# Layer 0 of a two-layer gated decoder rebuilt: four heads scored at once on row quarters, two transpose banks, routing one batch later

## The chip, the cores and the metric

The kernel runs on one core of a Trainium2 chip. The metric is the device time in microseconds (us) of one execution. TensorE is written PE in the profile (its weight loads PEld), VectorE is DVE, ScalarE is ACT, GpSimd is POOL and the queue of SyncE, which only issues transfers, is SP.

## The reference, cut to what matters

Eight batches of 256 rows by 256 columns go through two layers. Only the first layer's attention and routing concern this change. In float32:

```python
# layer 0, attention: 16 heads of 16 columns, chunks of 64 positions
xn = layernorm(x)
q, k, v = xn @ Wq + bq, ctx @ Wk + bk, ctx @ Wv + bv
scores = einsum('bqhd,bkhd->bhqk', q, k) * hd ** -0.5
mask = pos[None, :] < ((pos // 64 + 1) * 64)[:, None]      # a row sees the keys of its own chunk and of those before
attn = softmax(where(mask, scores, -1e9))
x = x + tanh(g_xattn[0]) * (einsum('bhqk,bkhd->bqhd', attn, v).reshape(b, s, d) @ Wo + bo)
# layer 0, ffn: 8 experts, each row goes to its best 2
xn = rms_norm(layernorm(x)) * norm_scale
top2, idx = top_k(xn @ w_router.T, 2);  weights = softmax(top2)
x = x + tanh(g_ffn[0]) * (sum_k weights_k * expert(idx_k, xn) + layernorm(x))
```

Layer 1 is a second attention (16 heads of 64 columns) and a second mixture, and is the longer part of the kernel.

## The kernel before, in words

The program has three phases. Phase A does layer 0's attention and routing, phase B the experts of layer 0, phase C the whole of layer 1. The change touches phase A, the order of two weight arrays in `laid_out`, and how the first four PSUM banks are declared.

Phase A handles one batch after the other: batch 0 is written out, batches 1 to 6 are a hardware loop, batch 7 and the rest of its work ("batch 8", `heads=False`) are written out again. A batch has 16 steps `s`, one for each head, and each engine has its own program text for a step; semaphores couple them. There is no scheduler: the order is that of the text. In a step:

- PE computes the scores of head `s` (`scores`, L873 and L874) into one of four PSUM banks, `S_BANK[s % 4]`. All 128 rows of the array are used, although a head has only 16 columns: the moving operand `kT` holds eight heads on 128 partitions, and the stationary operand `qz` is the projected query times a mask that is zero outside the head. Rows 64 to 127 of the result see one more chunk of keys, in a product of its own that uses only half of the array's columns (L874).
- DVE takes the negated row maxima of the two query tiles (L684, L685), ACT the exponentials with them as bias and the sums of the rows as a second result (L508), and ACT masks the query for the head four steps on (`masked_q`, L488).
- PE transposes the probabilities of the head three steps back, three blocks of 128 by 128, into the one bank `T_BANK` (L856 to L858); DVE copies them to `pT` (L693). After four heads PE multiplies them with the values, four heads side by side on the array's column quarters (`values`, L890), into `O_BANK`, and ACT copies the result to `oT` (L522).
- Into the steps the table `SCHED_A` puts other products ("jobs"), each into the bank of its family: `proj` (transposed input xT, queries and keys qk0, qk1, L797, values v0, v1, L804) in bank 6 for this batch or the next; `post` (inverse row sums rT, their spread bc0, bc1, output projection wo0, wo1, L818, transposed expert rows x2T, router rt, ranks of the choices) in bank 7 for the batch before.

```python
SCHED_A = [(1, "proj", "qk1", 0), (5, "proj", "v1", 0), (7, "proj", "xT", 1), (10, "proj", "qk0", 1),
           (13, "proj", "v0", 1), (3, "post", "rT", -1), (4, "post", "bc0", -1), (5, "post", "bc1", -1),
           (6, "post", "wo0", -1), (7, "post", "wo1", -1), (10, "post", "x2T", -1), (12, "post", "rt", -1),
           (14, "post", "rank", -1)]
```

DVE also normalises the next batch's input, makes the expert rows `xs` and their scaled copy `xt`, and picks the two experts of each row in chains of tiny operations. POOL takes the inverse square roots, adds the bias row, and scatters the expert rows to `rows_in` in HBM (L406). SP loads, after the inputs, the expert weights `w_up` and `w_dn` (12 MB), and each time that v1 is done it loads the next batch's context `cT`, in the same queue. qk0 of a batch waits for that batch's `cT`.

## Time and profile before

| | |
|---|---|
| median of 3 runs | 1290.13 us (1288.23 to 1293.77) |
| the profiled execution | 1291.47 us, span 1289.7 us |
| PE busy | 1173.9 us, 91% |
| DVE busy | 738.9 us, 57% |
| ACT busy | 525.5 us, 41% |
| POOL busy | 164.5 us, 13% |
| phase A | first scores at 27.33 us, last exponential done at 367.4 us |
| from there to phase B's first product | to 412.30 us |

Busy is the share of time in which at least one instruction of the engine runs. Records of one engine overlap (a matmul's record holds its way through the array), so what one instruction costs its engine is read from start to start of neighbours, not from its length. A matmul of 32-bit floats gives two records (a transpose gives one).

### The profile page before, as it was taken

How to read it: one execution, taken by the hardware profiler on the slowest of the kernel's cores; microseconds unless marked ns; L12 is line 12 of the kernel's file. 1: busy time of each engine (PE TensorE's matmuls, PEld its weight loads, DVE VectorE, ACT ScalarE, POOL GpSimd, SP SyncE). 2: the span in 40 equal slices, each digit the busy share in tenths (PEclk: the TensorE clock that was granted, in tenths of full speed). 3: DMA queues.
4: the chain of work that ended last, by engine and by line, in shares of the span. 5: the costliest groups of instructions: out<-in, count | busy, mean ns of one | idle time of the engine just before them, and what ended most of it. 6: DMA issues, size and time to landing. Idle time of an engine off the chain costs nothing. (4 is left out here: it accounts for less than half of the span.)

```text
span 1289.7 us, 24492 instructions
## 1 busy us (share of the span) xinstructions
PE 1173.9 (91%) x7722; PEld 893.4 (69%) x7723; DVE 738.9 (57%) x1817; ACT 525.5 (41%) x1721; POOL 164.5 (13%) x244
## 2 busy tenths in 40 slices
PE   3799999999972999999938999999999999999996
PEld 2577777777741566666627777878788887888775
DVE  2456666656643222222256767777786767777654
ACT  2556555665520222222235444344443534343321
POOL 2012212221222000000054020010101001000000
PEclk9899999999975999999969999999999999999998
DMA  8600000000003111111160000010100001000000
GB/s 260 254 9 17 20 12 24 24 17 8 17 17 124 48 49 41 48 45 45 37 204 11 16 18 9 2 33 0 33 0 22 10 0 33 0 9 1 10 2 15
DMA packets 38863, 49.80 MB, mean 39 GB/s; under 512 B 6528, under 2 KB 33536, under 8 KB 38816
## 3 DMA queue, kind: packets, MB, share of 16 engines
q1 hardware_dynamic: 34352, 40.28, 9.6%
q0 software_dynamic: 3120, 8.52, 2.0%
q10 hardware_dynamic: 1344, 0.40, 0.2%
q8 instruction: 27, 0.44, 0.1%
q14 instruction: 20, 0.16, 0.0%
HBM read 36.60 MB, written 12.58 MB: 38 GB/s over the span
## 5 line engine op out<-in xcount | busy, mean ns | idle before, releaser
L1378 ACT ACTIVATE prob<-bank,nmax 128x256 f32<-128x256 f32 x256 | 119.8, 476 | 141.9 <-DVE nmax L1622 141.9
L508 ACT ACTIVATE prob<-bank,nmax 128x128 f32<-128x128 f32 (+1 forms) x256 | 105.6, 418 | 123.3 <-DVE nmax L685 123.2
L1058 PE MATMUL bank<-w_up,xgT 128*128 x312 | 142.5, 600 | 0.8 <-ACT xgT L1004 0.8
L873 PE MATMUL bank<-kT,qz 128*128 128x64 f32 (+1 forms) x512 | 122.9, 322 | 0.0
L1031 DVE TENSOR_TENSOR hh<-bank,sg 128x512 f32<-128x512 f32 x39 | 27.0, 691 | 140.2 <-ACT sg L1010 140.2
L1058 PEld LDWEIGHTS bank<-w_up,xgT 128*128 128x128 f32 x312 | 57.0, 193 | 58.4 <-issue 58.4
L684 DVE TENSOR_REDUCE nmax<-bank 128x1 f32<-128x128 f32 x128 | 36.9, 288 | 100.2 <-PE bank L874 99.8
L1628 DVE COPY wv<-bank 128x512 f32<-128x512 f32 x128 | 87.5, 683 | 9.5 <-PE bank L1767 8.4
L1622 DVE TENSOR_REDUCE nmax<-bank 128x2 f32<-128x512 f32 x128 | 81.9, 682 | 17.5 <-PE bank L1778 16.2
L873 PEld LDWEIGHTS bank<-kT,qz 128*128 128x128 f32 x512 | 78.2, 189 | 15.7 <-issue 6.0
L1767 PE MATMUL bank<-ident,prob 128*128 128x128 f32 x512 | 84.3, 287 | 2.8 <-DVE wv L1628 2.8
L874 PE MATMUL bank<-kT,qz 128*64 128x64 f32 x512 | 84.2, 246 | 0.0
L1767 PEld LDWEIGHTS bank<-ident,prob 128*128 128x128 f32 x512 | 53.9, 141 | 36.5 <-issue 20.2
L1010 ACT ACTIVATE sg<-bank 128x512 f32<-128x512 f32 x39 | 23.3, 597 | 136.9 <-PE bank L1058 136.9
L874 PEld LDWEIGHTS bank<-kT,qz 128*64 128x64 f32 x512 | 48.9, 134 | 37.4 <-issue 28.8
L1070 PE MATMUL bank<-w_dn,hT 128*128 x312 | 73.9, 380 | 0.9 <-DVE hT L1038 0.9
L693 DVE COPY pT<-bank 128x384 f32<-128x384 f32 x128 | 70.2, 549 | 2.1 <-PE bank L858 2.1
L1791 PE MATMUL bank<-wv,V 128*64 128x256 f32 x512 | 69.4, 392 | 0.0
L1353 ACT ACTIVATE pre<-pre 128x256 f32<-128x256 f32 x64 | 26.7, 418 | 96.5 <-DVEq L1578 96.5
L488 ACT ACTIVATE qz<-qT,head_mask 128x256 f32<-128x256 f32 x128 | 64.2, 504 | 0.1
L1533 DVE TENSOR_TENSOR qk_lo<-bank,qk_hi 128x512 fp32r<-128x512 f32 x64 | 44.2, 690 | 30.9 <-ACT qk_hi L1336 29.4
L1749 PE MATMUL bank<-wd,hT 128*128 128x256 f32 x256 | 59.5, 387 | 2.4 <-DVE hT L1512 2.4
(296 smaller groups left out, 2811.9 us busy)
## 6 DMA issues: line engine op xcount, KB each, us to landing
w_up<-w_upT SPq DMA_DIRECT2D x8, 1024.0 KB, 14.2
xg<-rows_in SPq DMA_DIRECT2D x39, 128.0 KB, 2.0
rows_out<-yy SPq DMA_DIRECT2D x39, 128.0 KB, 1.7
w_dn<-w_downT SPq DMA_DIRECT2D x8, 512.0 KB, 12.2
cT<-ctxT SPq DMA_DIRECT2D x8, 256.0 KB, 2.7
cT_raw<-ctxT SPq DMA_DIRECT2D x8, 256.0 KB, 2.7
out<-ob SPq DMA_DIRECT2D x8, 256.0 KB, 2.2
x_all<-x SPq DMA_DIRECT2D x1, 1792.0 KB, 12.2
```

The source lines that it names most:

```text
L488: act.mul(qz[:, h % 8, :], qT[:, h // 8, :], head_mask[:, h % 8:h % 8 + 1]).then_inc(qz_ready, 1)
L508: ins = act.activation(prob[:, s % 4, c0:c1], S_BANK[s % 4][:, c0:c1], ACT.Exp, bias=nmax[:, s % 4, t:t + 1], accum_out=den[:, t, s:s + 1])
L693: dve.tensor_copy(pT[:, hb, :], T_BANK[:, 0:384]).then_inc(pT_taken, 1)
L873: mm(o[:, o0:o1 - CHUNK], q[:, q0:q0 + P], k[:, 0:keys - CHUNK], start=True, stop=True)
L874: ins = mm(o[CHUNK:P, o1 - CHUNK:o1], q[:, q0 + CHUNK:q0 + P], k[:, keys - CHUNK:keys], start=True, stop=True)
L1058: ins = pe.matmul(o[:], xgT[:, u, c * P:c * P + P], w_up[:, bass.ds(e * (DC * 2 * HID) + (c * 2 * HID + half * HID), HID)], start=c == 0, ...
L1070: ins = pe.matmul(Y_BANK[:, 0:D], hT[:, u, c * P:c * P + P], w_dn[:, bass.ds(e * (HC * D) + c * D, D)], start=c == 0, stop=c == HC - 1)
L1378: ins = act.activation(prob[:, s % 4, t * S:t * S + S], S_BANK[s % 2][:, t * S:t * S + S], ACT.Exp, bias=nmax[:, s % 4, t:t + 1], accum_ou ...
L1622: dve.tensor_reduce(nmax[:, (s + h) % 4, :], S_BANK[h][:].rearrange("p (t k) -> p t k", t=TT), AX.X, ALU.max, negate=True).then_inc(nmax_r ...
L1628: dve.tensor_copy(pT[:, (s - 2) % NPT1, :], T_BANK[:]).then_inc(pT_taken, 1)
L1767: ins = pe.transpose(o[:, kt * S + t * P:kt * S + t * P + P], p[:, t * S + kt * P:t * S + kt * P + P], ident[:])
L1791: ins = mm(O_BANK[HD1 * j:HD1 * j + HD1, 0:S], V[:, g // 2 % 2, kt, g % 2 * P + HD1 * j:g % 2 * P + HD1 * j + HD1], pT[:, (2 * g + j) % NP ...
```

## The change

1. Scores: a group of four heads at once. The masked query `qz` is made once for each projection, in two forms: form 0 keeps the even heads of 16 partitions, form 1 the odd ones. A row quarter of the array (32 partitions) then holds one head and 16 zero rows, and four heads lie on the four quarters. There are 16 products for a group (before, 16 for four heads too), each 32 rows by 64 columns, in the order of four heads, then chunk, then query tile; they go to the four banks of `heads_bank`. The weights' columns in `laid_out` are put in the order of the heads that this gives.
2. A group's scores wait for all exponentials of the group before, since all four banks are written. One reduction takes the maxima of two heads.
3. Transposes go to two banks in turn (4 and 5); ACT copies the first two heads of a group and DVE the last two. `O_BANK` becomes bank 6, which the proj jobs and x2T share, so each of them waits for `oT`'s copy of the last values. Bank 7 holds post and the router's jobs.
4. v0 and v1 become one job of twice the width. ACT makes `qz` in the consumption of qk0 and qk1 (two operations in place of `qT`), and the 16 `masked_q` of a batch are gone.
5. DVE's statistics of x move to batch 0, its normalising and `xt` to POOL, whose two roots are shorter. Expert rows and routing of a batch run two batches behind (`b - 2`) instead of one, so the loop covers batches 2 to 6 and two batches without heads follow (8 and 9).

The core of the diff:

```diff
+PE_A = [(1, "proj", "qk1", 0), (1, "post", "rT", -1), (2, "post", "bc0", -1), (3, "turn2", "x2T", -2),
+        (4, "post", "bc1", -1), (5, "proj", "v", 0), (6, "route", "rt", -2), (8, "route", "rank", -2),
+        (9, "proj", "xT", 1), (10, "post", "wo0", -1), (13, "proj", "qk0", 1), (14, "post", "wo1", -1)]
...
-                    act.activation(qT[:, c, :], r[:, 0:S], ACT.Identity, bias=bqk[:, 0, c:c + 1])
+                    for a in range(2):
+                        act.activation(qz[:, c, a, :], r[:, 0:S], ACT.Identity, bias=bqm[:, c, a:a + 1],
+                                       scale=turn_mask[:, a:a + 1])
...
-                act.mul(qz[:, h % 8, :], qT[:, h // 8, :], head_mask[:, h % 8:h % 8 + 1]).then_inc(qz_ready, 1)
...
+                        for n in range(2):
+                            act.wait_ge(nmax_ready, G * 2 + n + 1)
+                            for h in (g * G0 + 2 * n, g * G0 + 2 * n + 1):
+                                weigh(h, 0)
+                                weigh(h, 1).then_inc(probs_ready, 1)
+                            if n == 0 and g == 0:
+                                consume(fam["proj"], "qk1", b)
+                            if n == 0 and g == 3 and front:
+                                consume(fam["proj"], "qk0", b + 1)
...
-                        dve.tensor_reduce(nmax[:, s % 4, 0:1], sc[:, 0:P], AX.X, ALU.max, negate=True)
+                        for j in (0, 2):
+                            dve.tensor_reduce(nm[:, 0, j:j + 2], heads_bank[:, j:j + 2, 0:P], AX.X, ALU.max, negate=True)
+                            dve.tensor_reduce(nm[:, 1, j:j + 2], heads_bank[:, j:j + 2, P:3 * P], AX.X, ALU.max,
+                                              negate=True).then_inc(nmax_ready, 1)
...
                 for t, (o0, o1) in enumerate(((0, P), (P, 3 * P))):
-                    mm(o[:, o0:o1 - CHUNK], q[:, q0:q0 + P], k[:, 0:keys - CHUNK], start=True, stop=True)
-                    ins = mm(o[CHUNK:P, o1 - CHUNK:o1], q[:, q0 + CHUNK:q0 + P], k[:, keys - CHUNK:keys], start=True, stop=True)
+                    for n in range(2):
+                        seen, q0 = o1 - o0 - CHUNK + n * CHUNK, t * P + n * CHUNK
+                        for j in range(G0):
+                            rows = slice(SLOT0 * j, SLOT0 * j + SLOT0)
+                            ins = mm(S_BANK[j][CHUNK * n:CHUNK * n + CHUNK, o0:o0 + seen], qz[rows, c, a, q0:q0 + CHUNK],
+                                     kT[rows, c, 0:seen], start=True, stop=True)
...
+                    if s % G0 == 0:
+                        if turned:
+                            turn(b, g, 0)
+                            turn(b, g, 1)
+                        if heads:
+                            scores(b, g)
+                        if s >= 8 and heads or s < 8 and post:
+                            values(b, g, heads, tail, front)
+                        if turned:
+                            turn(b, g, 2)
+                            turn(b, g, 3)
+                    for f, job, bt in due(PE_A, s, b, post, heads, front, tail):
+                        fill(fam[f], job, bt, G - 1 if f == "proj" and (later(b) or g >= 2) else None)
```

PE inside the loop, one head of the kernel before (the scores' four products, then the transposes of the head three steps back), and what it waits for:

```order
L873 MATMUL bank<-kT,qz 128x64 [waits probs_ready,qz_ready]
L874 MATMUL bank<-kT,qz 64x64
L873 MATMUL bank<-kT,qz 128x192
L874 MATMUL bank<-kT,qz 64x64
L852 REGISTER_ALU
L856 MATMUL bank<-ident,prob 128x128 [waits pT_taken,probs_ready]
L857 MATMUL bank<-ident,prob 128x128
L858 MATMUL bank<-ident,prob 128x128
```

PE inside the loop of the changed kernel, from the second transposed head of group 2 on: the scores of four heads and behind them the values:

```order
L908 MATMUL bank<-ident,prob 128x128 [waits pT_last_taken]
L909 MATMUL bank<-ident,prob 128x128
L910 MATMUL bank<-ident,prob 128x128
L918 REGISTER_ALU [waits proj_taken]
L924 MATMUL heads_bank<-kT,qz 64x64 [waits probs_ready]
L924 MATMUL heads_bank<-kT,qz 64x64 x3
L924 MATMUL heads_bank<-kT,qz 64x128 x4
L924 MATMUL heads_bank<-kT,qz 64x192 x4
L924 MATMUL heads_bank<-kT,qz 64x256 x4
L931 REGISTER_ALU
L120 REGISTER_ALU [waits out_taken,pT_last_taken,pT_first_taken]
L950 MATMUL bank<-pT,V 32x256 [waits proj_taken]
```

The scores moved from one head at a time, which waited only for the head four steps back, to four heads that wait for the last exponential of the group before.

ACT inside the loop of the changed kernel, group 0 from the copy of `oT` on: exponentials of two heads, then the consumption of qk1, then the other two heads:

```order
L537 COPY oT<-bank 128x256 [waits post_taken]
L540 ISA
L544 ISA [waits rinv_ready]
L512 ACTIVATE prob,den<-heads_bank,nmax 128x128 [waits nmax_ready]
L512 ACTIVATE prob,den<-heads_bank,nmax 128x256
L512 ACTIVATE prob,den<-heads_bank,nmax 128x128
L512 ACTIVATE prob,den<-heads_bank,nmax 128x256
L116 REGISTER_ALU
L491 ACTIVATE qz<-bank,bqm,turn_mask 128x256 [waits scores_ready,proj_ready]
L491 ACTIVATE qz<-bank,bqm,turn_mask 128x256
L493 ACTIVATE kT<-bank,bqk 128x256
L544 REGISTER_ALU
```

Before, the consumption of qk1 stood between two heads whose scores had other banks to go to; now the second half of the group's exponentials, and with it the next group's scores, is behind it.

## Rows read from the trace of the kernel before

**Rows 1.** The page's first line, and its first section's row of TensorE

```profile
span 1289.7 us, 24492 instructions
PE 1173.9 (91%) x7722; PEld 893.4 (69%) x7723; DVE 738.9 (57%) x1817; ACT 525.5 (41%) x1721; POOL 164.5 (13%) x244
```

**Rows 2.** Busy time by stage: stretch, its length, busy (instructions), granted clock, DMA

```profile
150.00:192.61 42.61, 42.52 (x319) 32.52 (x319) 27.69 (x93) 25.33 (x93) 10.20 (x16) 1.00 0.06 18
368.00:372.00 4.00, 2.95 (x26) 1.62 (x26) 2.26 (x6) 0.00 (x0) 2.91 (x3) 0.77 0.28 100
```

**Rows 3.** Instructions in order of time (start, length), TensorE, job xT

```profile
133.02 0.60 PE L790 MATMUL bank<-ident,xn 128*128 128x128 f32 x4
...
175.62 0.60 PE L790 MATMUL bank<-ident,xn 128*128 128x128 f32 x4
```

**Rows 4.** Instructions in order of time, TensorE: one head, then job qk0

```profile
157.61 0.33 PE L873 MATMUL bank<-kT,qz 128*128 128x64 f32 x2
...
158.13 0.59 PE L873 MATMUL bank<-kT,qz 128*128 128x192 f32 x2
158.65 0.33 PE L874 MATMUL bank<-kT,qz 128*64 128x64 f32 x2
158.91 0.33 PE L856 MATMUL bank<-ident,prob 128*128 128x128 f32 x1
...
159.29 1.03 PE L797 MATMUL bank<-xnT,wq 128*128 128x256 f32 x4
...
161.02 0.33 PE L873 MATMUL bank<-kT,qz 128*128 128x64 f32 x2
```

**Rows 5.** Instructions in order of time, TensorE: values on column quarters

```profile
155.03 0.86 PE L890 MATMUL bank<-pT,V 128*32 128x256 f32 x16
155.82 0.43 PE L873 MATMUL bank<-kT,qz 128*128 128x64 f32 x2
```

**Rows 6.** Instructions in order of time, TensorE, layer 1's scores on row halves

```profile
903.95 0.28 PE L1778 MATMUL bank<-qk_hi 64*128 64x256 f32 x2
904.07 0.28 PE L1778 MATMUL bank<-qk_hi,qk_lo 64*128 64x256 f32 x2
```

**Rows 7.** Groups by line and shape, VectorE, 100 to 340 us, and of the page

```profile
L693 DVE COPY pT<-bank 128x384 f32<-128x384 f32 x91 | 49.9, 549 | 0.0
L685 DVE TENSOR_REDUCE nmax<-bank 128x1 f32<-128x256 f32 x91 | 37.6, 414 | 0.0
...
L603 DVE CAST rT<-bank 16x256 fp32r<-16x256 f32 x6 | 2.4, 404 | 0.0
...
L1622 DVE TENSOR_REDUCE nmax<-bank 128x2 f32<-128x512 f32 x128 | 81.9, 682 | 17.5 <-PE bank L1778 16.2
```

**Rows 8.** Instructions in order of time, ScalarE: one head and the operations behind

```profile
176.13 0.37 ACT L508 ACTIVATE prob<-bank,nmax 128x128 f32<-128x128 f32 x1 [2.24 <-DVE nmax L685]
...
176.49 0.47 ACT L508 ACTIVATE prob<-bank,nmax 128x256 f32<-128x256 f32 x1
...
176.94 0.50 ACT L488 ACTIVATE qz<-qT,head_mask 128x256 f32<-128x256 f32 x1
177.34 0.58 ACT L460 COPY xnT<-bank 128x512 f32<-128x512 f32 x1
```

**Rows 9.** Instructions in order of time, TensorE: first scores, and qk0 of batch 1

```profile
27.33 0.33 PE L873 MATMUL bank<-kT,qz 128*128 128x64 f32 x2
...
55.70 0.77 PE L797 MATMUL bank<-xnT,wq 128*128 128x256 f32 x1 [6.45 <-DMA cT<-ctxT]
```

**Rows 10.** Instructions in order of time, several engines: from the last exponential to phase B

```profile
367.19 0.20 ACT L508 ACTIVATION_READ_ACCUMULATOR prob<-bank,nmax 128x1 f32 x1
...
375.33 3.78 PE L818 MATMUL bank<-wo,oTn 128*128 128x256 f32 x8 [0.78 <-DVE oTn L609]
...
388.36 0.73 DVE L573 TENSOR_SCALAR xs<-xp,mv,lnw 128x256 f32<-128x256 f32 x2 [3.56 <-POOL lnw L394]
...
412.30 0.66 PE L1050 MATMUL bank<-ident,xg 128*128 128x128 f32 x2 [16.06 <-DMA xg<-rows_in]
```

More of the change, by code:

```diff
@@ L456, in consume @@
                 r = f.bank(job)
-                if job in ("xT", "x2T", "qk0", "qk1", "v0", "v1"):
-                    f.wait_ready(act, job, bt)
+                f.wait_ready(act, job, bt)
                 if job == "xT":
@@ new lines, in batch @@
+            def batch(b, tail, post, front, heads=True):
+                for g in range(G0):
+                    G = b * G0 + g
+                    if g == 1 and tail:
+                        consume(fam["turn2"], "x2T", b - 2)
+                    if g == 2 and heads:
+                        consume(fam["proj"], "v", b)
+                    if g == 3 and front:
+                        consume(fam["proj"], "xT", b + 1)
+                    if g >= 1 and heads or g < 1 and post:
+                        if later(b) or g >= 3:
+                            act.wait_ge(out_ready, G - 2)
+                        for j in range(2):
+                            act.wait_ge(pT_ready, G * G0 - G0 + j + 1)
+                            act.copy(pT[:, (g * G0 - G0 + j) % NPT, :], T_BANK[j][:, 0:384]).then_inc(pT_first, 1)
+                    if g >= 2 and heads or g < 2 and post:
+                        act.wait_ge(out_ready, G - 1)
+                        if g == 0 and tail:
+                            fam["post"].wait_taken(act, "bc1", b - 2)
+                        if g == 2 and post:
+                            fam["post"].wait_taken(act, "bc0", b - 1)
+                        act.copy(oT[:, (g - 2) % G0, :], O_BANK[:, 0:S]).then_inc(out_taken, 1)
@@ L816, in fill @@
                     t = int(job[2])
+                    if later(bt):
+                        fam["route"].wait_taken(pe, "rank", bt - 1)
                     for g in range(G0):
```

408 lines of the change are left out of this document (212 added, 196 removed).

## The prediction

> **What bounds the kernel now.** The page comes first: a span of 1289.7 us with TensorE busy for 1173.9 us of it [rows 1]. Busy time over stages says where the change can act. In the batch from 150.00 to 192.61 us TensorE is busy 42.52 of 42.61 us, VectorE 27.69, ScalarE 25.33, GpSimd 10.20, at a granted clock of 1.00 [rows 2]: phase A is bound by TensorE alone, and no other engine needs more than two thirds of a batch. The rows in order of time give the period: xT of one batch starts at 133.02, of the next at 175.62, so 42.60 us for a batch [rows 3]. With the last exponential done at 367.4 [rows 10], seven periods back puts the start of batch 1 at 69.2.
>
> One head on TensorE [rows 4]: its scores start at 157.61, its neighbours' transposes at 158.91, the next job at 159.29. So 1.30 us of scores and 0.38 us of transposes; 16 heads are 26.9 of the 42.6 us. The product of 192 columns takes 0.52 us from start to start, and the half-width one behind it 0.26. The rest of a batch: qk0 is eight records of 256 columns in 1.73 us (159.29 to 161.02), or 0.84 ns for each column of a record; qk1, both halves of v together, wo0 and wo1 are as long. Values take 0.79 us for 16 records of four heads [rows 5].
>
> **What the change removes and adds on TensorE.** *Scores.* A group of four heads has 16 products, 32 records, of 64, 128, 192 and 256 columns, eight records each: 5120 columns. One after the other they would cost 5120 times 0.84 ns, or 4.3 us, against 4 x 1.30 = 5.2 us before. Do quarters run side by side? No row shows row quarters. Values run four column quarters: 3072 columns in 0.79 us [rows 5], where one after the other would be 2.6. Layer 1's scores run two row halves: a pair of 256 columns each 0.12 us [rows 6], where one alone costs 0.215. Both shared forms run side by side in full, so I scale the values' time by columns: 5120/3072 x 0.79 = 1.3 us (1.6 if scaled by records). Bounds: 0.8, as if both chunks overlapped too, and 4.3. I take 1.3. Removed per batch: 16 x 1.30 - 4 x 1.3 = 15.6 us.
>
> The row behind this also shows what a change of the array's form costs: 0.52 us for two records whose 384 columns stream in 0.32. The Trainium skill, TensorEngine Tiling (Array Packing), section Key Properties, says that changing the tiling mode drains the engine; the trace agrees with these 0.2 us. A group after the change has three such changes of form where four heads had sixteen and more.
>
> So TensorE's work in a batch falls from 42.6 to about 27 us. That is below what the other engines allow together, because scores now form a ring.
>
> **The ring.** All four banks are written by a group, so its scores wait for the last exponential of the group before (the order above). For one group, counted from the start of its scores:
> - scores and the way of the last one through the array: 1.5 us;
> - VectorE's first pair of maxima: one reduction of 256 elements, 0.41 us, and one of 512, 0.68 us [rows 7], less a little overlap: 1.05. The second pair is hidden behind exponentials;
> - ScalarE: 0.81 us a head, from 176.13 to 176.94 [rows 8], four of them and the last one's end: 3.35;
> - hand-overs: 0.1.
>
> That is 6.0 us. In groups 0 and 3 ScalarE consumes qk1 or qk0 between the second and the third head: three operations of 256 elements at 0.40 us (176.94 to 177.34, [rows 8]) and some 0.6 us of waiting for a product that TensorE starts only 2.9 us into the group and finishes at 4.7. Those are 7.8 us.
>
> Against it stands TensorE's own queue: transposes 1.5, scores 1.3, values 0.85, so 3.7 us in each group, and its jobs:
> - group 0: qk1 1.73, rT, bc0 and x2T about 1.0. rT is consumed only after VectorE's two pairs of maxima (2.0 us), two copies (0.55 each, [rows 7]) and then two operations of 0.40 [rows 7]: bc0 and, behind the expert rows, x2T wait for it, some 1.7 us. Together 8.1 us, just above the ring.
> - group 1: bc1, v 1.73, rt about 0.85: 6.75 us, above the ring's 6.0.
> - group 2: rank, xT 0.5, wo0 1.73. VectorE comes 0.6 us late from the second choice, and wo0 must wait until VectorE has taken the ranks, about 1.2 us of idle time: 7.1 us.
> - group 3: the ring, 7.8 us; qk0 and wo1 fit in it.
>
> The batch is 29.75 us, a saving of 12.85 us where TensorE's sum alone would give 15.6. VectorE has about 24 us of work in it (before 27.69; half the copies and all of normalising leave), ScalarE about 22 (16 masks of 0.40 leave, eight copies and two further projections come). Normalising and `xt` on GpSimd cost nothing on the path: even twice its 10.20 us [rows 2] fits into 29.75, each result is due a batch later, and if the cover went it would be xT in group 2 that is late, by 1 to 3 us.
>
> **The ends.** Start: first scores at 27.33 us before [rows 9]; the masked biases that ScalarE now waits for come behind the bias row on VectorE, so 28.3. Batch 0 doesn't profit in full. qk0 of batch 1 waits until 55.70 for the transfer of `cT`, which stands behind the experts' weights in SP's queue [rows 9]. That transfer doesn't come earlier. After the change TensorE reaches qk0 at about 51 us and waits too; then qk0 on the slow clock (3.7 us), its consumption 1.2, two heads 1.7, and the second batch begins at 62.4, 6.8 us earlier than before. The batches that follow: batch 1, which has no routing, 28.2; five in the loop, 148.75; batch 7, which prepares none, 27.9. The last exponential is done at 267.3 against 367.4: 100.1 us.
>
> Tail: before, 44.9 us from there to phase B's first product at 412.30 [rows 10], a chain of single steps on a slow clock (wo0 3.78 us for eight records). Now the routing of batch 6 stands in the middle of it: x2T, rt, both choices and the ranks, about 6.5 us, must be done before wo0. GpSimd's roots ahead of the expert rows, 3.56 us of VectorE's waiting before [rows 10], shrink by 2.3. Net 4 us longer. Phases B and C keep their instructions.
>
> Sum, against the profiled execution's 1291.5 us: - 100.1 + 4 = 1195. The median of before is 1.3 us lower than that execution, so 1194.
>
> **Rivals.**
> 1. *More waiting in the groups.* Each group has five or six hand-overs between three engines, with VectorE at 80% and TensorE at 90% of the batch. If each group loses another 1 us, the time is 1194 + 31 = 1225. For it: the bank shared by proj, x2T and the values makes TensorE wait for ScalarE's copy. Against it: values come early in each group. The Trainium skill, the same page, section PSUM Bottleneck, warns that once TensorE is sped up, evacuating PSUM may be the bound; the figures of VectorE and ScalarE above are this case's form of it.
> 2. *The groups are shorter.* Scores at 0.8 us and no wait for the ranks give 27.5 us a batch: 1176.
> 3. *Quarters don't run side by side*, so the change does not do what it says. Scores at 4.3 us lengthen each group by 3.0, a batch by 12, and the time is 1194 + 8 x 12 = 1290, as before. Against it speak both shared forms [rows 5, 6]. Pairs only (2.2 us) would give 1222.
> 4. *The clock falls, and the kernel is slower.* At a granted clock below full TensorE's work doubles. Around 370 us, where TensorE was busy 2.95 of 4 us with short waits between transposes, the granted clock went to 0.77 on its way to half [rows 2]. After the change TensorE is busy nine tenths, not ten. With the clock low throughout, its 27 us of a batch become some 50 with the waits, so + 20 x 7: 1335. It decides from about two thirds of the time on the low level. The Trainium skill, TensorE: Matmul & The Clock Gate, Part 4, says that transposes don't count as busy for the gate in the way products do, and transposes have a larger share now; the trace has none of that in the batches before, at 1.00. Low now and then gives 1210 to 1250.
>
> **How the numbers follow.** The forecast, 1182 to 1210 by batches of 28.3 to 31.5 us: 0.52. Rival 1: 0.18. Rival 2, to 1165: 0.13. Rival 3: 0.06 for pairs, 0.03 for one after the other. Rival 4: 0.05 for a part of the time, 0.03 for all of it. A measurement of this kernel tells from no change what is over 0.5%, 6.5 us. Slower by more: 0.03 (rival 4, the whole time). Within: 0.03 (rival 3, one after the other). Faster: 0.94. The range from 1170 to 1236 leaves out a fifth: the upper part of rivals 3 and 4, the tail of rival 1 and that of rival 2.
>
> **What would show it.** TensorE's period from xT to xT near 30 us; the scores' line at 1.0 to 1.6 us for 32 records, with starts of four heads together; idle time of TensorE before the scores put down to ScalarE's exponentials, and before bc0 and x2T to VectorE; ScalarE's longest waits on the maxima; `cT` still at 55.7 us with TensorE waiting for it; a granted clock of 1.00 in the loop. I am wrong if the scores take over 2 us a group, if the clock drops inside the loop, or if a wait that I have hidden (the normalised input from GpSimd, the scatter ahead of the expert rows) shows up in each batch.

## The result, and the profile after

The changed kernel takes 1207.24 us, the median of four runs (1205.96 to 1208.77), against 1291.95 for four runs of the kernel before on the same chip. The ratio is 0.9353, with a 95% interval of [0.933, 0.9376]. The forecast was 1194, its range 1170 to 1236, and "faster" had a chance of 0.94. The forecast is 13 us short, and that is much more than the runs scatter; the sections below find where they are.

The page's first line and its first section's row of the engines, after:

```profile
span 1204.2 us, 23723 instructions
PE 1048.7 (87%) x7658; PEld 794.2 (66%) x7659; DVE 693.6 (58%) x1596; ACT 500.3 (42%) x1665; POOL 196.6 (16%) x252
```

TensorE's busy time fell from 1173.9 us [rows 1] to 1048.7, by 125.2, and the span only from 1289.7 to 1204.2, by 85.5. The 40 us between them are new waiting. The batch is where to look for it. Busy time by stage, after: stretch, its length, then for each engine busy (instructions), granted clock, DMA share, GB/s. The second and third stretch run from one xT to the next:

```profile
126.00:140.18 14.18, 12.36 (x148) 9.28 (x148) 8.47 (x26) 7.86 (x30) 3.75 (x4) 0.76 0.07 18
140.18:171.82 31.64, 26.69 (x312) 19.67 (x310) 21.43 (x62) 22.22 (x86) 13.23 (x15) 0.95 0.07 25
171.82:203.53 31.71, 26.72 (x314) 20.02 (x310) 21.46 (x62) 22.32 (x86) 13.24 (x15) 0.95 0.08 25
203.53:233.85 30.32, 25.33 (x312) 18.80 (x310) 21.44 (x62) 22.22 (x86) 13.25 (x15) 1.00 0.08 26
```

A batch fell from 42.61 us [rows 2] to some 31.7 (the five in the loop take 30.3 to 32.7, 156.75 together). TensorE was busy for all but 0.1 us of it before; now it idles for 5. And the granted clock, 1.00 in the batches before, is 0.95 in two of these stretches and 0.76 in a part of a batch: for a part of these stretches TensorE ran at the lower of its two levels, 1.2 GHz in place of 2.4.

Which of the four groups waits? Instructions in order of time on TensorE, the scores alone, after (start, length, line, operands, records, idle time before and what ended it):

```profile
183.75 0.91 PE L924 MATMUL heads_bank<-kT,qz 32*64 32x64 f32 x32 [0.78 <-ACT prob L512]
194.49 1.19 PE L924 MATMUL heads_bank<-kT,qz 32*64 32x64 f32 x32
200.99 0.91 PE L924 MATMUL heads_bank<-kT,qz 32*64 32x64 f32 x32
207.97 0.91 PE L924 MATMUL heads_bank<-kT,qz 32*64 32x64 f32 x32
215.45 0.91 PE L924 MATMUL heads_bank<-kT,qz 32*64 32x64 f32 x32 [0.79 <-ACT prob L512]
```

The differences of the starts are the groups: 10.74, 6.50, 6.98 and 7.48 us, where the forecast had 8.1, 6.75, 7.1 and 7.8. Three groups are within 0.35 us. Group 0 is 2.6 us too long. The inside of that group, in the same view, without the transposes:

```profile
184.59 0.86 PE L950 MATMUL bank<-pT,V 128*32 128x256 f32 x16
...
188.11 0.61 PE L848 MATMUL bank<-ident,rinv 128*16 128x128 f32 x4
189.68 0.50 PE L853 MATMUL bank<-rT,sel 128*128 128x256 f32 x2 [0.95 <-DVE rT L627]
192.18 1.11 PE L869 MATMUL bank<-ident,xs 128*128 128x128 f32 x4 [2.00 <-DVE xs L601]
```

From the scores at 183.75 to the values at 184.59 are 0.84 us, which is what 16 products on row quarters cost. bc0 waits 0.95 us for the sums' reciprocals, as forecast. x2T waits 2.00 us for the expert rows `xs`. Behind that wait the granted clock is lower (0.57 from 191.50 to 195.50 us, 1.00 ahead of it and from 197 us on), and a transpose takes 0.21 us from start to start where it took 0.11. VectorE in order of time at that place:

```profile
189.21 0.41 DVE L627 TENSOR_TENSOR rT<-bank,rT 16x256 fp32r<-16x256 f32 x1
189.65 2.29 DVE L601 TENSOR_SCALAR xs<-xp,mv,lnw 128x256 f32<-128x256 f32 x2
```

the first of its two operations by itself (the same view from 189.64 to 189.70 us)

```profile
189.65 1.24 DVE L601 TENSOR_SCALAR xs<-xp,mv,lnw 128x256 f32<-128x256 f32 x1
```

and GpSimd:

```profile
186.82 2.44 POOL L416 TENSOR_SCALAR xt<-xp,mv,lnw 128x256 f32<-128x256 f32 x2 [0.22 <-POOLq L160]
189.47 1.27 POOL L419 TENSOR_TENSOR x_all<-xp,xt 128x512 f32 x1 [0.21 <-POOL xt L416]
190.70 1.09 POOL L387 TENSOR_TENSOR xn<-x_all,mv 128x512 f32 x1
```

The two operations of `xs` took 0.73 us before [rows 10]. Here they take 2.29, and not because VectorE has something else to do. The first began 0.18 us after GpSimd had begun a sum of two tensors and ends at 190.89, 0.15 us behind the end of that sum (190.74). The second ends at 191.94, again 0.15 us behind the end of GpSimd's next operation (191.79). It looks as if each had stood behind one of them. That is a coincidence in time, not yet a cause; it became the study's first question. The group of these operations, VectorE, 100 to 270 us (busy, mean ns), beside those that answer to [rows 7]:

```profile
L719 DVE TENSOR_REDUCE nmax<-heads_bank 128x2 f32<-128x512 f32 x44 | 30.0, 681 | 0.0
L732 DVE COPY pT<-bank 128x384 f32<-128x384 f32 x44 | 22.1, 543 | 0.2 <-PE bank L910 0.2
L601 DVE TENSOR_SCALAR xs<-xp,mv,lnw 128x256 f32<-128x256 f32 x10 | 10.8, 1122 | 0.2
```

Maxima and copies, which read PSUM, cost what they did before, 681 and 543 ns. Of the groups compared here only `xs`, which reads and writes SBUF, grew.

The ends, on TensorE in order of time: qk0 of batch 1, the first scores of batch 1, and phase B's first product.

```profile
54.99 2.04 PE L838 MATMUL bank<-xnT,wq 128*128 128x256 f32 x4 [7.75 <-DMA cT<-ctxT]
...
61.92 0.48 PE L924 MATMUL heads_bank<-kT,qz 32*64 32x64 f32 x9 [2.52 <-ACT prob L512]
...
324.60 0.66 PE L1120 MATMUL heads_bank<-ident,xg 128*128 128x128 f32 x2 [16.00 <-DMA xg<-rows_in]
```

TensorE waits 7.75 us for `cT` (6.45 before, [rows 9]), and batch 1 begins at 61.92. The last exponential is done at 276.4, against 367.4 before [rows 10]; from there to phase B are 48.2 us, where before there were 44.9. So the span's 85.5 us are 91.0 from the batches, less 3.3 in the tail and 2.2 in phases B and C.

### The profile page after: what moved, and what is told of

Its sections match the earlier page's. It is cut to its first block and busy times, and to the rows that moved or that the text cites. A ratio compares the mean times of both kernels' runs of the same rounds, so it can differ in the third digit from the quotient of the medians.

```text
span 1204.2 us, 23723 instructions
## 1 busy us (share of the span) xinstructions
PE 1048.7 (87%) x7658; PEld 794.2 (66%) x7659; DVE 693.6 (58%) x1596; ACT 500.3 (42%) x1665; POOL 196.6 (16%) x252
## 5 line engine op out<-in xcount | busy, mean ns | idle before, releaser
L1448 ACT ACTIVATE prob<-heads_bank,nmax 128x256 f32<-128x256 f32 x256 | 119.8, 476 | 142.2 <-DVE nmax L1692 142.2
L1128 PE MATMUL heads_bank<-w_up,xgT 128*128 x236 | 110.6, 606 | 0.8 <-ACT xgT L1074 0.8
L512 ACT ACTIVATE prob<-heads_bank,nmax 128x128 f32<-128x128 f32 (+1 forms) x256 | 104.2, 433 | 9.4 <-DVE nmax L719 9.4
L1698 DVE COPY wv<-heads_bank 128x512 f32<-128x512 f32 x128 | 87.6, 685 | 10.3 <-PE heads_bank L1837 9.4
L1692 DVE TENSOR_REDUCE nmax<-heads_bank 128x2 f32<-128x512 f32 x128 | 82.0, 682 | 17.8 <-PE heads_bank L1848 16.5
L1837 PE MATMUL heads_bank<-ident,prob 128*128 128x128 f32 x512 | 84.5, 288 | 2.3 <-DVE wv L1698 2.3
L1861 PE MATMUL heads_bank<-wv,V 128*64 128x256 f32 x512 | 70.3, 396 | 0.0
L1603 DVE TENSOR_TENSOR qk_lo<-bank,qk_hi 128x512 fp32r<-128x512 f32 x64 | 44.2, 691 | 30.5 <-ACT qk_hi L1406 29.4
L1140 PEld LDWEIGHTS bank<-w_dn,hT 128*128 128x128 f32 x312 | 56.3, 190 | 7.6 <-issue 1.6
L1794 PE MATMUL bank<-wo,wk 128*128 128x256 f32 x256 | 58.0, 379 | 0.6 <-DVE xp L1622 0.6
L512 ACT ACTIVATION_READ_ACCUMULATOR prob<-heads_bank,nmax 128x1 f32 x256 | 55.9, 218 | 0.0
L1448 ACT ACTIVATION_READ_ACCUMULATOR prob<-heads_bank,nmax 128x1 f32 x256 | 52.0, 203 | 0.0
```

What stands on the lines that cost most here:

```text
L512: return act.activation(prob[:, s % NPT, c0:c1], S_BANK[s % G0][:, c0:c1], ACT.Exp, bias=nmax[:, s // G0 % 2, t, s % G0:s % G0 + 1], accum ...
L1128: ins = pe.matmul(o[:], xgT[:, u, c * P:c * P + P], w_up[:, bass.ds(e * (DC * 2 * HID) + (c * 2 * HID + half * HID), HID)], start=c == 0, ...
L1140: ins = pe.matmul(Y_BANK[:, 0:D], hT[:, u, c * P:c * P + P], w_dn[:, bass.ds(e * (HC * D) + c * D, D)], start=c == 0, stop=c == HC - 1)
L1448: ins = act.activation(prob[:, s % 4, t * S:t * S + S], S_BANK[s % 2][:, t * S:t * S + S], ACT.Exp, bias=nmax[:, s % 4, t:t + 1], accum_ou ...
L1603: dve.tensor_tensor(qk[1][:, p % 2, :], r[:], qk[0][:, p % 2, :].bitcast(F32), ALU.subtract).then_inc(taken, 1)
L1692: dve.tensor_reduce(nmax[:, (s + h) % 4, :], S_BANK[h][:].rearrange("p (t k) -> p t k", t=TT), AX.X, ALU.max, negate=True).then_inc(nmax_r ...
```

## The experiments

All ratios are against the kernel before, whose median in the three sessions was 1288.8, 1291.36 and 1288.7 us. "After" is the changed kernel.

**1. The expert rows earlier.** Theory A: the overlap with GpSimd makes `xs` slow and group 0 long.

```diff
                     if s == 0 and post:
                         dve.wait_ge(probs_ready, b * NH)
                         invert(1)
+                    if s == 0 and tail:
+                        expert_rows(b - 2)
...
-                    if s == 2 and tail:
-                        expert_rows(b - 2)
```

> VectorE makes the expert rows xs of batch b-2 at step 0, right behind the inverse row sums, instead of at step 2; nothing else moves. Theory A (the miss of the prediction is in group 0, where the two xs operations run beside GpSimd's xt and take 2.3 us instead of 0.73, and x2T on TensorE waits for them 2 us): at step 0 GpSimd is only at its tiny roots, so the two operations take 0.7 to 0.9 us again, x2T waits for nothing, group 0 falls from 10.7 us to 7.6 to 8.3 us in the six batches that have it, and the time is 1188 to 1193 us. Theory B (the operations are slow in their new form wherever they stand, or the chain rT to bc0 sets group 0 anyway): xs still takes 2 us, now ahead of the copies of pT, and the time is 1203 to 1210 us.

Measured: 1187.35 us (1184.81 to 1188.36), ratio 0.9201 [0.9174, 0.9228], 20 us below after: theory A on the time. (It names `xt` as the neighbour; by the rows above it is the sum and the operation behind it.) VectorE in order of time:

```profile
203.72 0.64 DVE L601 TENSOR_SCALAR xs<-xp,mv,lnw 128x256 f32<-128x256 f32 x2
```

The group's mean is 383 ns again, the four groups are 7.52, 6.21, 6.98 and 7.47 us, a batch is 28.18, and its stretch has the granted clock at 1.00:

```profile
172.53:200.71 28.18, 25.20 (x309) 18.80 (x310) 19.86 (x60) 22.06 (x87) 13.48 (x15) 1.00 0.09 28
```

TensorE's busy time in the batch fell by 1.5 us too, with the same instructions: at the lower clock they had been longer. The move was worth 20 us. It doesn't show by itself that GpSimd is to blame: an earlier place could have helped for another reason. Experiments 2, 3 and 4 bear on that. Nor are the 20 us the wait alone: in the profiled execution 1.6 us of them are in batch 1, which makes no expert rows (27.20 us there in after, 25.61 here).

**2. The projections' consumption behind all four heads.**

```diff
-                            if n == 0 and g == 0:
+                            if n == 1 and g == 0:
                                 consume(fam["proj"], "qk1", b)
-                            if n == 0 and g == 3 and front:
+                            if n == 1 and g == 3 and front:
                                 consume(fam["proj"], "qk0", b + 1)
```

> ScalarE consumes qk1 and qk0 behind all four heads of groups 0 and 3, not between the second and the third. Theory A (group 3 is a ring whose length is exponentials plus the consumption plus 0.65 us in which ScalarE waits for TensorE's product): the 0.65 us go, group 3 falls from 7.5 to 6.9 us in seven batches, group 0 hardly changes since x2T is later there, and the time is about 1203 us (1200 to 1205). Theory B (group 3 is bound by TensorE's own queue, wo1 and the transposes): no change, 1206 to 1209 us.

Measured: 1184.32 us (1183.4 to 1185.89), ratio 0.9178 [0.9153, 0.9202]. Both theories missed, by some 20 us. Group 3 fell from 7.48 to 6.78 us (TensorE goes through it without a wait now, so this is its own work), and group 0 from 10.74 to 8.16, which nothing in the edit aimed at. VectorE in order of time, with `xs` at its old place in the program:

```profile
205.45 0.78 DVE L601 TENSOR_SCALAR xs<-xp,mv,lnw 128x256 f32<-128x256 f32 x2
```

and GpSimd's two operations around it:

```profile
203.31 2.44 POOL L416 TENSOR_SCALAR xt<-xp,mv,lnw 128x256 f32<-128x256 f32 x2 [0.22 <-POOLq L160]
205.96 1.39 POOL L419 TENSOR_TENSOR x_all<-xp,xt 128x512 f32 x1 [0.21 <-POOL xt L416]
```

Now `xs` begins first, 0.5 us ahead of GpSimd's sum. It takes 0.78 us, and the sum takes 1.39 instead of 1.27. So who begins first goes through, and the other waits. `xt`, which reads one tensor, holds VectorE up less. Its second operation ends at 205.75, and the first of the two of `xs`, begun 0.3 us ahead of that, takes 0.46 us and ends at 205.91, behind it. The second then gets in ahead of the sum and takes 0.32. But in batch 7 of this kernel the first begins 0.67 us ahead of the end of `xt` (233.25 against 233.92) and is done in 0.41 us, beside it; so only the last part of `xt` is in the way.

**3. More work for GpSimd.** If the order of the two decides, then delaying GpSimd must make the kernel faster, although nothing is taken out and something is put in. The square root is taken twice:

```diff
                 step.done(pool.tensor_tensor(w[:, 3, :], w[:, 2, :], nhalf[:], ALU.pow))
+                step.hold()
+                step.done(pool.tensor_tensor(w[:, 3, :], w[:, 2, :], nhalf[:], ALU.pow))
```

> After with one thing added on POOL and none on DVE: the square root of the second statistics is taken twice, some 0.9 us more of POOL's work in each batch, ahead of the sum x_all that now begins 0.2 us before xs. Theory A (the xs products of DVE take 2.3 us only because POOL's two-input sum over the same 128x512 tile is under way when they begin): they begin first now and take 0.8 us, group 0 falls from 10.7 to 8 to 9 us, and the kernel, although it does more, takes 1188 to 1198. Theory B (they take 2.3 us because of anything POOL does in this stretch, or because of their place in group 2): still 2.3 us, 1207 to 1212.

Measured: 1194.16 us (1192.44 to 1195.23), ratio 0.9257 [0.9226, 0.9288]. The kernel does 0.9 us more in each batch on GpSimd and is 13 us faster. VectorE, in order of time:

```profile
184.61 0.95 DVE L603 TENSOR_SCALAR xs<-xp,mv,lnw 128x256 f32<-128x256 f32 x2
```

GpSimd:

```profile
182.66 2.44 POOL L418 TENSOR_SCALAR xt<-xp,mv,lnw 128x256 f32<-128x256 f32 x2 [0.22 <-POOLq L160]
185.31 1.39 POOL L421 TENSOR_TENSOR x_all<-xp,xt 128x512 f32 x1 [0.21 <-POOL xt L418]
```

The first operation of `xs` by itself (the same view from 184.60 to 184.70 us):

```profile
184.61 0.63 DVE L603 TENSOR_SCALAR xs<-xp,mv,lnw 128x256 f32<-128x256 f32 x1
```

It ends at 185.24, 0.14 us behind the end of `xt` (185.10), and the second takes 0.32 us ahead of the sum. x2T waits 0.67 us in place of 2.00. The groups are 8.33, 6.20, 6.98 and 7.47 us, and the clock is 1.00 in the batch. This is the cause shown from the side of GpSimd alone, without touching VectorE's program. The Trainium skill, SBUF — State Buffer, section Terms, says that VectorE and GpSimd share a pair of SBUF ports, which one of them holds for a whole instruction while the other is blocked. The traces agree for the two-tensor operations: an operation of `xs` that began up to 0.8 us behind one of them ended 0.15 us behind its end, and reductions and copies out of PSUM are unchanged beside them. For `xt` they agree only in part: an operation of `xs` under way at its end waits for that end, in the last 0.3 to 0.5 us, and one that began 0.67 us ahead of it was not held. There the measurement decides.

**4. wo1 twice.** It was made for another question: is there room in group 3?

```diff
-                    for g in range(G0):
+                    for g in range(G0) if t == 0 else 2 * list(range(G0)):
                         ins = mm(r[:, 0:D], oTn[:, g, t * P:t * P + P], wo[:, g, :], start=g == 0, stop=g == G0 - 1)
```

> After with wo1's eight products issued twice into the same bank (the second pass adds to the first, so the second half of each query tile's output is doubled and the output is not the reference's). Theory A (group 3 is set by the ring through ScalarE, and TensorE waits 0.78 us for the last exponential behind wo1): of 1.73 us more only 1.0 shows, + 7 us, 1214. Theory B (group 3 is set by TensorE's own work): + 1.73 x 7 = 12 us, 1219. Theory C (hidden whole): 1207.

(The expectation errs on the sum: the second pass starts it anew, so the result is that of one pass.) Measured: 1198.81 us (1198.28 to 1201.27), ratio 0.9295 [0.9263, 0.9327]. All three theories missed on the time: eight more products a batch made the kernel 8 us faster. Group by group the answer is there. Group 3, on TensorE in order of time:

```profile
142.46 0.91 PE L924 MATMUL heads_bank<-kT,qz 32*64 32x64 f32 x32
...
146.61 3.62 PE L859 MATMUL bank<-wo,oTn 128*128 128x256 f32 x16
...
150.81 0.91 PE L924 MATMUL heads_bank<-kT,qz 32*64 32x64 f32 x32
```

is 8.35 us, 0.87 more than the 7.48 of after: of the 1.73 us put in (3.62 against 1.89), the 0.78 that TensorE had waited for ScalarE were free, and the [0.78 <- prob] is gone. Theory A's mechanism holds in group 3. But wo1's later end makes `xp`, the statistics and with them GpSimd's sum later, `xs` comes first (186.54 against 187.21 us) and takes 0.93 us, and group 0 is 8.30 us instead of 10.74. A third way to the same gain.

**5. Do the row quarters matter, and what does their order?** First the order, head by head instead of four heads in turn:

```diff
-                for t, (o0, o1) in enumerate(((0, P), (P, 3 * P))):
-                    for n in range(2):
-                        seen, q0 = o1 - o0 - CHUNK + n * CHUNK, t * P + n * CHUNK
-                        for j in range(G0):
+                for j in range(G0):
+                    for t, (o0, o1) in enumerate(((0, P), (P, 3 * P))):
+                        for n in range(2):
+                            seen, q0 = o1 - o0 - CHUNK + n * CHUNK, t * P + n * CHUNK
```

> The same 16 products of a group in another order: all four of one head, then the next head, so that neighbours stand on the same row quarter. Theory A (the 0.83 us for 32 records come from four quarters that stream side by side, and TensorE starts its instructions in order): neighbours can share only the two column halves, a group's scores take 2 to 4 us instead of 0.83, and since they are on the ring or in TensorE's queue in every group the time rises by 8 x 4 x (1.2 to 3.2), to 1245 to 1310 us. Theory B (a product of 32 rows by 64 columns is short by itself, whatever its neighbour): no change, 1205 to 1210 us.

Measured: 1207.22 us (1204.98 to 1209.92), ratio 0.9364 [0.9333, 0.9395], no change from after. TensorE in order of time:

```profile
182.78 0.96 PE L924 MATMUL heads_bank<-kT,qz 32*64 32x64 f32 x32 [0.78 <-ACT prob L512]
183.66 0.86 PE L950 MATMUL bank<-pT,V 128*32 128x256 f32 x16
```

The scores take 0.88 us instead of 0.84. Either products of one quarter find their way beside those of another in any order, or 26 ns is what a record of this size costs whatever it touches. So the second kernel has all products read quarter 0:

```diff
-                            rows = slice(SLOT0 * j, SLOT0 * j + SLOT0)
+                            rows = slice(0, SLOT0)
```

> After with every product of the scores reading row quarter 0 instead of the quarter of its head; the three other heads of a group are computed from the first one's rows, so the output is not the reference's. The 32 products now share one quarter of the rows and can't lie side by side. Theory A (the 26 ns from start to start come from four quarters taking turns): each product pays its own columns, between the 2.6 us of the scores alone by before's 1.30 us for one head's eight on the whole array and 4.3 us; groups get 1 to 3 us longer, 1240 to 1300. Theory B (26 ns is what any small product costs, quarters or not): the scores stay at 0.8 to 1.0 us and the time within 3 us of 1207.

Measured: 1295.94 us (ten runs, 1289.49 to 1297.97), ratio 1.0029 [1.0004, 1.0054]. TensorE in order of time:

```profile
167.38 3.42 PE L924 MATMUL heads_bank<-kT,qz 32*64 32x64 f32 x32
...
176.06 3.61 PE L924 MATMUL heads_bank<-kT,qz 32*64 32x64 f32 x32
```

Without four quarters a group's scores take 3.42 us, four times as long, and the rest of the change, all of it still there, brings nothing: the time is the one before. A batch is 43.6 us, against 42.6 before [rows 3]. The excess of 2.58 us over 0.84, in 32 groups, is 83 of the 88.7 us. That these are so near is not a closed account: the clock is lower than in after (0.84 in the batch from 153.69 us), and against that `xs` is back at 0.73 us in this batch, so the collision of experiments 1 to 4 is absent from it. The two were not separated.

**6. The transfer of `cT` ahead of the last two experts' weights.**

```diff
+            def next_context(b):
...
             for e in range(E):
+                if e == 6:
+                    next_context(0)
                 sp.dma_start(v["w_up_v"][:, e], v["w_upT"][e].rearrange("(c p) h -> p c h", p=P)).then_inc(moe_loaded, 16)
...
-            next_context(0)
```

> SP issues the context of batch 1 before the weights of experts 6 and 7 instead of behind all of them. Theory A (the transfer lands late because 12 MB stand in front of it in its queue): it lands at 47 to 49 us instead of 55.0, TensorE waits 0 to 2 us instead of 7.75, the clock stays at full, qk0 takes 1.7 instead of 3.7 us, and the time falls by 7 to 10 us, to 1197 to 1200. Theory B (it is slow because the memory system is busy with whatever is in flight, wherever it stands): it lands 1 to 3 us earlier, 1204 to 1206 us.

Measured: 1199.63 us (1198.17 to 1200.42), ratio 0.9295 [0.927, 0.932]. qk0 of batch 1, on TensorE:

```profile
48.82 1.03 PE L839 MATMUL bank<-xnT,wq 128*128 128x256 f32 x4
```

It begins at 48.82 instead of 54.99, without a wait and at half the duration: the granted clock is 1.00 there, where after, behind its wait of 7.75 us, has 0.50 (54.99 to 58.00 us). Batch 1 begins 8.0 us earlier (53.90), and the medians differ by 7.6. Between the two profiled executions it is not that simple: by the start of batch 7 only 4.0 of the 8.0 us are left (241.87 against 245.87), since the clock is 0.90 to 0.95 in all five loop batches of this one and in three of five in after, and at the end 5.5 us are. Whether the earlier start or chance set the clock here is open.

**7. The three edits together.** Experiments 1, 2 and 6 in one kernel.

> The three edits together: xs computed in group 0 ahead of POOL's sum, qk0 and qk1 of a group behind all its heads, cT of batch 1 loaded ahead of the last two experts' weights. Theory A (the parts are separate): xs alone gave 1187.4, qk_last alone 1184.3, and both removed the same 2.3 us of slow xs from each of five batches, so they do not add; what qk_last has of its own is group 3 (7.47 to 6.78 us, 0.7 x 6 = 4 us) less what group 0 got longer (8.16 against 7.52, 0.6 x 6). With the 7.6 us of cT: 1174 to 1180. Theory B (the 7.6 us of cT was a start that other work then gave back once the rest is shorter): 1181 to 1187.

Measured: 1173.24 us (1172.13 to 1176.93), ratio 0.9101 [0.9073, 0.9129]. This is 0.8 us below theory A's range and far from theory B's. The groups are 8.02, 6.20, 6.99 and 6.77 us.

**8. Where are the scores on the path?** Experiment 7 with each group's scores computed twice.

```diff
-                for t, (o0, o1) in enumerate(((0, P), (P, 3 * P))):
+                for t, (o0, o1) in 2 * list(enumerate(((0, P), (P, 3 * P)))):
```

> c1_three with the scores of a group computed twice, one after the other (32 more products, 0.83 us by the trace of after). Theory A (the scores stand on the path in every group of batches 0 to 7): + 0.83 x 32 = 26.6 us over c1_three. Theory B (in the groups where the transposes wait for the softmax ring anyway, groups 1 and 2 by my sums, only part of it shows): + 8 to 18 us.

Measured: 1190.87 us (1188.72 to 1192.36), ratio 0.9224 [0.9192, 0.9255], 17.6 more. TensorE in order of time:

```profile
151.32 1.59 PE L925 MATMUL heads_bank<-kT,qz 32*64 32x64 f32 x64
158.18 1.59 PE L925 MATMUL heads_bank<-kT,qz 32*64 32x64 f32 x64
165.18 1.59 PE L925 MATMUL heads_bank<-kT,qz 32*64 32x64 f32 x64
172.64 1.59 PE L925 MATMUL heads_bank<-kT,qz 32*64 32x64 f32 x64
```

The second set costs 0.68 us (1.59 against 0.91). These are the starts of groups 1, 2, 3 and of the next group 0, whose own successor follows at 181.36. So the groups are 6.86, 7.00, 7.46 and 8.72, where experiment 7 has 6.20, 6.99, 6.77 and 8.02: three of them paid 0.66 to 0.70, and group 2 paid 0.01. Three times 0.68, in eight batches, is 16.3 of the 17.6 us. Theory B's size came out, with one group that hides it and not the two that I had named. In group 2 TensorE's wait for the ranks ahead of wo0 shrank in return, from 1.18 us in experiment 7 to

```profile
162.60 1.99 PE L860 MATMUL bank<-wo,oTn 128*128 128x256 f32 x8 [0.63 <-DVE base L669]
```

This edit can't tell whether a group is bound by TensorE's own queue or by the ring, since the scores stand in both. The rows of experiment 7 can: TensorE goes through groups 1 and 3 without a wait, so they are its own work. Group 2 has a wait of its own, which experiment 10 goes for.

**9. qk1 back in the middle of group 0.** Of experiment 7 only qk0 stays last:

```diff
-                            if n == 1 and g == 0:
+                            if n == 0 and g == 0:
                                 consume(fam["proj"], "qk1", b)
```

> c1_three with one part taken back: qk1 is consumed between the second and third head of group 0 again, as in after; only qk0 of group 3 stays behind the four heads. Theory A (behind the four heads, qk1's consumption makes x2T late, which shares its bank: TensorE waits 0.35 us more in group 0 of c1_three and the group takes 8.02 us, where e1_xs_early with qk1 in the middle took 7.52): 0.5 us less in a batch, 1168 to 1171. Theory B (the second pair of exponentials, now 1.9 us later, gives it back): 1173 or more.

Measured: 1170.85 us (1169.6 to 1174.46), ratio 0.9083 [0.9055, 0.9112]. Group 0 is 7.52 us again, a batch 27.48 instead of 27.98. That is theory A, seen in the groups; the two intervals overlap, so the total does not show it.

**10. The ranks before the second pair of maxima.** In the kernel of experiment 9, as in after, wo0 waits for VectorE to take the ranks, whose bank it shares. TensorE in order of time, experiment 9:

```profile
151.15 1.99 PE L860 MATMUL bank<-wo,oTn 128*128 128x256 f32 x8 [1.21 <-DVE base L669]
```

```diff
                             dve.tensor_reduce(nm[:, 1, j:j + 2], heads_bank[:, j:j + 2, P:3 * P], AX.X, ALU.max,
                                               negate=True).then_inc(nmax_ready, 1)
+                            if s == 8 and j == 0 and tail:
+                                ranks(b - 2)
...
-                    if s == 8 and tail:
+                    if s == 8 and tail and not heads:
                         ranks(b - 2)
```

> c2_qk0_last with one edit: VectorE takes the ranks between the first and the second pair of group 2's maxima, 1.0 us earlier. Theory A (group 2 is as long as it is because wo0 waits 1.18 us for the ranks' bank, and the second pair is hidden behind the exponentials): group 2 loses 0.6 to 0.9 us in six batches, 4 to 5 us less than c2_qk0_last. Theory B (the ring bounds group 2 in any case, as d4_scores_twice left it at 7.00 us with the scores doubled; what wo0 gains is waited away before the next scores): within 1 us of c2_qk0_last.

Measured: 1168.57 us (1164.3 to 1170.01), ratio 0.9048 [0.9019, 0.9077], the fastest of the study. The same place, experiment 10:

```profile
175.55 1.99 PE L862 MATMUL bank<-wo,oTn 128*128 128x256 f32 x8 [0.25 <-DVE base L669]
178.63 0.91 PE L927 MATMUL heads_bank<-kT,qz 32*64 32x64 f32 x32 [0.43 <-ACT prob L513]
```

The wait fell from 1.21 to 0.25 us, and a new one of 0.43 stands before the next scores: the ring now bounds this group. It is a ring with a late start, though. The scores begin at 172.07 and VectorE is at the second choice until its first maxima,

```profile
174.20 0.42 DVE L719 TENSOR_REDUCE nmax<-heads_bank 128x2 f32<-128x256 f32 x1
```

2.13 us behind them, where group 0 of after has 0.97. The group is 6.57 us instead of 6.99, so 0.42 of the 0.96 us came through, between the two theories. Six times 0.42 is 2.5 us, the medians differ by 2.3, and the intervals overlap; the gain is shown by the group, not by the total. A batch is now 27.07 us, with TensorE busy for 25.31 of it.

## Why the prediction was right, and where not

**The scores.** Forecast 1.3 us a group between bounds of 0.8 and 4.3; measured 0.84, the lower bound, so this term was mis-sized. The lower bound's reason was that the two chunks, which write different halves of the columns, overlap as well. Experiment 5 fits that: on one quarter the products take 3.42 us and not the 4.3 of one after the other, so they overlap in part even there. The chunks alone were not tested. Rival 3, one after the other at 1290 us, came out near its time when experiment 5 made it true (1296), on a smaller excess (2.6 us a group, not 3.0) and a lower clock, so its time is in part luck. The mechanism holds: without the four quarters side by side nothing of the gain is left.

**The ring and the groups.** The ring with a consumption in it was forecast at 7.8 us and is 7.48 in group 3. Without one I had 6.0, and it is shorter too. Groups 1 and 2 of batch 1, which has no routing, both end in a wait for the last exponential (TensorE, after):

```profile
70.81 0.91 PE L924 MATMUL heads_bank<-kT,qz 32*64 32x64 f32 x32 [0.44 <-ACT prob L512]
76.32 0.91 PE L924 MATMUL heads_bank<-kT,qz 32*64 32x64 f32 x32 [0.39 <-ACT prob L512]
81.80 0.91 PE L924 MATMUL heads_bank<-kT,qz 32*64 32x64 f32 x32 [0.15 <-ACT prob L512]
```

They take 5.51 and 5.48 us. The first term of the sum was too long: maxima begin 0.97 us behind the start of the scores, not 1.5. The 6.57 us of group 2 in experiment 10 are this ring and VectorE's late start there, 1.16 us, which the prediction had at 0.6. Groups 1, 2 and 3 were each forecast within 0.35 us in this batch, and the waits are the named ones: `prob` 0.78 us before group 0's scores, `rT` 0.95 before bc0, the ranks 1.21 before wo0. In group 1 that is partly luck: 6.50 us hold a stretch at the lower clock, and without it, in experiments 1 to 3, the group is 6.20, less than the 6.75 of the sum by about what the scores were mis-sized. With the collision avoided and `xs` in its place (experiment 3) a batch is 28.98 us, with `xs` ahead too (experiment 1) 28.18; the forecast was 29.75.

**Group 0 was mis-sized, and a step behind it failed.** The term was 8.1 us, the measured one 10.74. The step is the sentence that normalising and `xt` on GpSimd cost nothing on the path. I had asked whether GpSimd has the time (10.2 us of 29.75; it has, 13.2 of 31.7 are busy) and when its results are due, and named the wait that this would show as, xT's. There is none. What I didn't ask is what the work does to VectorE while it runs: its operations now lie beside an SBUF operation of VectorE that TensorE waits for. The cost has two parts, which two batches of after show (busy time by stage, each from its first scores to the next batch's):

```profile
183.75:215.45 31.70, 26.70 (x309) 20.01 (x309) 21.45 (x60) 22.31 (x87) 13.24 (x15) 0.95 0.08 25
215.45:245.87 30.42, 25.34 (x310) 18.84 (x310) 21.45 (x60) 22.32 (x87) 13.23 (x15) 1.00 0.08 26
```

`xs` takes 2.29 us in the first and 2.28 in the second, so the wait is the same and the clock is not. At full clock the collision costs 1.4 us a batch (30.42 against the 28.98 of experiment 3). In three of the five loop batches the clock fell behind the wait, which costs 1.2 to 2.3 us more (31.65 to 32.72 us): TensorE's products take longer, in the end of group 0 and the start of group 1. The waits of bc0 and x2T, put at 1.7 us together, are 2.95 in after and 1.62 in experiment 3, so the chain was sized rightly without the collision. Together that is 13 us by experiment 3, which is the whole miss: with the collision all but gone, and 0.9 us more on GpSimd as the only edit, the kernel takes 1194.16 us. That this is the forecast to 0.2 us is luck, since its terms err both ways: the scores, the ring and the groups behind them were forecast too long, group 0 by itself, 8.33 us there, too short. Experiment 1's 20 us hold more than the collision, as `xs` also comes earlier there. Rival 1, "each group loses another 1 us", would have been 1225 us, and its mechanism is not what happened: one group lost it all.

**The clock.** Rival 4 for a part of the time did happen, and with it a sign that the prediction named for being wrong, a lower clock inside the loop: 0.76 in the stretch from 126.00 us and 0.95 in the two behind it. It was not a cause of its own, since in experiments 1 and 3, with the wait gone or short, the batches read are at 1.00.

**The ends.** Batch 1 was forecast to begin at 62.4 us and began at 61.92, and took 27.2 us (forecast 28.2). The five loop batches took 156.75 (148.75), batch 7 30.5 (27.9). Those four differences, -0.5, -1.0, +8.0 and +2.6, are the 9.1 us between the last exponential at 276.4 and the forecast's 267.3. The tail's 4 us more were 3.3. Phases B and C became 2.2 us longer with the same instructions (879.6 us against 877.4); in the other kernels of this study, which leave them alone too, they take 877.5 to 879.8, so most of that may be scatter. The one kept trace of before can't settle it. And `cT`, whose lateness the forecast had right, was worth 7.6 us to move.

## What to carry to other kernels

When work moves to an idle engine, ask two questions, not one: whether it has the time, and what that work shares with the engines on the path while it runs. Between GpSimd's operations here and VectorE's `xs`, both in SBUF, it was decided by who began first, so this kernel's time jumped by over 1% when something upstream moved by less than a microsecond, and two experiments that added work made it faster; read such an experiment group by group before believing its total. A buffer ring that is written by a whole group gains from what is taken out of the way between the first and the last read, until another wait binds: one consumption moved behind the last read gained 0.7 us in group 3 and cost 0.5 in group 0 (experiment 9).

## What the runs showed of the hardware

- Products on four row quarters and two column halves: 32 records in 0.84 us with the change of form behind them, 0.88 us when a quarter's eight records stand together, 3.42 us when all are on one quarter. A second set added 0.68 us, 21 ns a record. The first eight records, of 64 columns, begin within 0.05 us; the same view of after as for the groups above, cut off at 183.80 us:

```profile
183.75 0.37 PE L924 MATMUL heads_bank<-kT,qz 32*64 32x64 f32 x8 [0.78 <-ACT prob L512]
```

  The Trainium skill, TensorE: Matmul & The Clock Gate, Part 3, says that products on different row groups start a few ns apart. The trace agrees: eight starts in 0.05 us are some 7 ns apart.
- VectorE's `tensor_scalar` of 256 elements from SBUF to SBUF: 383 ns on average in experiment 1, 1122 in after. One that begins while a two-tensor operation of GpSimd runs ends 0.15 us behind it (after: 1.24 us in place of 0.32 to 0.41). One under way at the end of GpSimd's `tensor_scalar` ends 0.14 to 0.16 us behind that, and took 0.46 to 0.63 us when it began 0.3 to 0.5 us ahead; begun 0.67 us ahead it took 0.41 (experiments 2 to 4, batch 7). The reverse: 1.27 us of GpSimd's sum become 1.39 when `xs` had begun 0.5 to 0.7 us earlier.
- Such waits are in no list of waits: VectorE counts as busy in them, and so 1.6 us of VectorE's 21.46 busy us in a batch of after were waiting (19.86 in experiment 1).
